# Deciding the bins on VectorE alone, so that TensorE's program is one loop

**Profiler page.** The page is one execution under the profiler, slowest core; times in us unless marked ns, Lnnn a source line. Parts: engine busy times, 40 slices in busy tenths (PEclk is TensorE's granted clock), DMA queues, the critical chain, the costliest instruction groups (busy, mean ns, idle before and its releaser), DMA issues.

```text
span 3731.8 us, 185928 instructions
## 1 busy us (share of the span) xinstructions
PE 3176.9 (85%) x80944; PEld 2447.0 (66%) x80944; DVE 3320.4 (89%) x5169; ACT 3320.3 (89%) x2818; POOL 0.9 (0%) x5
## 2 busy tenths in 40 slices
PE   6879898998889889798898889889798997989855
PEld 6867676776767667676676667667676776767611
DVE  8989999999989889899898989999898998989833
ACT  6679998998989889898898989999898998989866
POOL 0000000000000000000000000000000000000000
PEclk9999999999999999999999999999999999999966
DMA  3368787887878778787787878878787787878787
GB/s 122 112 167 243 230 237 226 223 239 219 243 206 236 225 212 239 205 237 226 213 239 213 246 205 229 226 226 242 204 238 225 221 236 200 242 213 228 211 200 180
DMA packets 259542, 810.44 MB, mean 217 GB/s; under 512 B 29312, under 2 KB 29696, under 8 KB 226432
## 3 DMA queue, kind: packets, MB, share of 16 engines
q1 hardware_dynamic: 259200, 806.05, 76.9%
HBM read 537.50 MB, written 268.44 MB: 216 GB/s over the span
## 4 chain that ended last, share of the span: by engine, by line
PE 32%; DVE 25%; issue 25%; ACT 17%; ACTq 1%; DVEq 0%; DMA 0%; SPq 0%
PE counts L521 17%; DVE onehot_h L389 8%; PE pre L560 7%; PE logit L575 7%; DVE onehot_l L389 7%; ACT gate L284 6%; ACT att L333 4%; ACT hidden L292 3%; DVE high L467 2%; DVE x L406 2%; DVE att L490 2%; ACT raw L300 2%; PE diag L533 1%; DVE quanta L456 1%; DVE low L454 1%
## 5 line engine op out<-in xcount | busy, mean ns | idle before, releaser
L521 PEld LDWEIGHTS counts<-onehot_l,onehot_h 128*128 128x128 fp8e5 x65536 | 1977.5, 99 | 303.4 <-issue 296.1
L521 PE MATMUL counts<-onehot_l,onehot_h 128*128 128x64 fp8e5 x65536 | 2044.2, 194 | 126.7 <-issue 91.1
L389 DVE TENSOR_SCALAR onehot_h<-high 128x2048 uint16<-128x2048 uint16 x2048 | 1292.4, 683 | 55.3 <-issue 32.6
L406 DVE TENSOR_TENSOR x<-x,gate 128x1024 f32<-128x1024 f32 x512 | 624.1, 1219 | 315.1 <-ACT gate L284 309.9
L560 PE MATMUL pre<-att,w_part 64*64 64x512 bf16 x6144 | 480.8, 415 | 401.9 <-DVE att L490 271.0
L292 ACT ACTIVATE hidden<-pre,norm 128x1024 f32<-128x1024 f32 x512 | 664.3, 1297 | 164.4 <-PE pre L560 163.0
L284 ACT ACTIVATE gate<-logit,norm 128x1024 f32<-128x1024 f32 x512 | 665.1, 1299 | 29.9 <-PE logit L575 29.4
L389 DVE TENSOR_SCALAR onehot_l<-low 128x2048 uint16<-128x2048 uint16 x1024 | 658.0, 686 | 0.0
L575 PE MATMUL logit<-hidden,w 64*64 64x512 f32 x4096 | 591.2, 647 | 3.5 <-ACT gate L284 1.4
L333 ACT ACTIVATE att<-x,edge 128x2048 int16<-128x2048 f32 x256 | 538.6, 2104 | 0.0
L300 ACT ACTIVATE raw<-counts 128x512 f32<-128x512 f32 x512 | 352.2, 688 | 198.1 <-PE counts L521 184.3
(11 more groups left out here) (39 smaller groups left out, 365.4 us busy)
## 6 DMA issues: line engine op xcount, KB each, us to landing
x<-in_x SPq DMA_DIRECT2D x256, 1024.0 KB, 5.8
x<-in_x SPq DMA_DIRECT2D x512, 512.0 KB, 6.5
out_y<-x SPq DMA_DIRECT2D x1024, 256.0 KB, 4.2
keys<-in_keys SPq DMA_DIRECT2D x1, 256.0 KB, 2.7
sel<-in_sel SPq DMA_DIRECT2D x1, 128.0 KB, 2.5
pick<-in_pick SPq DMA_DIRECT2D x1, 65.0 KB, 1.9
ident<-in_ident SPq DMA_DIRECT2D x1, 64.0 KB, 1.9
w_rest<-in_w1t SPq DMA_DIRECT2D x1, 32.0 KB, 1.9
```

What stands on the lines that cost most here:

```text
L389: return V.tensor_scalar(dst, src.rearrange("p (t u) -> p t u", u=U), abs(by), mask, op, ALU.bitwise_and)
L406: V.tensor_tensor(cols, cols, gate[s][:, :], ALU.mult).then_inc(s_product, 1)
L521: last = T.matmul(counts[h][:, WN * g:WN * (g + 1)], oh[:, WM * at:WM * (at + 1)], ol[:, WN * at:WN * (at + 1)], start=t % PACK == 0, stop ...
```

**Timings so far.**

- median of 3 runs: 3723.3 us (3719.13 to 3731.19)
- the profiled execution: 3733.79 us, its span 3731.8 us
- busy: TensorE matmul, VectorE, ScalarE: 85%, 89%, 89%
- chain that ended last: PE 32%, DVE 25%, issue 25%, ACT 17%
- PEld (L521 and L560) idle on "issue": 296.1 and 486.8 us
- VectorE (L389) idle on "issue": 32.6 us in 13 stretches
- the DVE ops of one decision: L432 twice, L438: 0.75 us together, 0.67 us
- spacing of steps while only the first pass runs (165 to 194 us): 9.7 us
- spacing of steps while only the second pass runs (3573 to 3583 us): 10.3 us
- instruction queues q8 and q14: 3.18 and 1.21 MB

**Reference program.**

```python
# x: (16, 64, 256, 256) fp32
flat = x.reshape(B * C, H * W)
in_range = (flat >= 0.0) & (flat <= 255.0)
idx = clip((flat * (256 / 255.0)).astype(int32), 0, 255)
hist = zeros((B * C, 256)).at[rows, idx].add(in_range)
dominant = hist.argmax(-1).reshape(B, C)            # one bin for each image and channel
att = (floor(x) != dominant[:, :, None, None])
a = relu(bn1(einsum('bchw,oc->bohw', att, conv1_w) + conv1_b))
a = sigmoid(bn2(einsum('bchw,oc->bohw', a, conv2_w) + conv2_b))
return x * a
```

**Patch.** TensorE's transpose and spreading matmuls of the decision are gone, and no pair is special any more: `pairs` runs one loop over almost the whole program. VectorE turns the 32x32 maxima itself, takes the bins as integers and writes `edge` in four pieces of 32 partitions, all in one place. For this the first pass loads the channels in another order (a step takes four channels of one half of the 64, the next step four of the other half). The second pass follows one step sooner.

```diff
-L_LOAD2 = 21
-L_HALVES = 22
-L_CONV = 23
-L_OUT = 24
+L_LOAD2 = 20
+L_HALVES = 21
+L_CONV = 22
+L_OUT = 23
@@ def pairs
-    with eng.Fori(4, many + 2) as r:
+    with eng.Fori(4, many + 3) as r:
         body(Pair(r, 4))
-    body(Pair(many + 2, many + 2, 1))
     body(Pair(many + 3, many + 3))
-    with eng.Fori(many + 4, 2 * many + 2) as r:
+    with eng.Fori(many + 4, end + 2) as r:
         body(Pair(r, many + 4))
-    if images > 2:
-        with eng.Fori(2, images) as n:
-            body(Pair(n * many + 2, 2 * many + 2, n))
-            with eng.Fori(3, many + 2) as r:
-                body(Pair(n * many + r, 2 * many + 3))
-    body(Pair(end + 2, end + 2, images))
+    body(Pair(end + 2, end + 2))
     with eng.Fori(end + 3, end + many + 3) as r:
         body(Pair(r, end + 3))
@@ SyncE
-                        src = x[ds(i * CH, CH), :].rearrange("c (p t) -> p c t", p=P)
+                        half, quad = (j - L_LOAD1) % 2, oc.o * 2 + (j - L_LOAD1) // 2
+                        row = (quad // DUETS) * C + (quad % DUETS) * CH + half * R
+                        src = x[ds(row, CH), :].rearrange("c (p t) -> p c t", p=P)
@@ ScalarE
-                            act.wait_ge(s_edge, oc.image)
+                            act.wait_ge(s_edge, oc.image * (P // R))
@@ VectorE, decide and j == 1
                         V.tensor_reduce(best[0:TROWS, :], sums[0:TROWS, :, :], axis=AX.X, op=ALU.max).then_inc(s_best, 1)
-                    if decide and j == 2:
-                        m2 = oc.image * 2 - 2
-                        dve.wait_ge(s_spread, oc.image)
-                        V.tensor_tensor(spread[:, :], bins, pick[:, P:P + SLOTS], ALU.mult)\
-                            .then_inc(s_edge2, 1)
-                        dve.wait_ge(s_edge2, m2 + 1)
-                        V.tensor_reduce(dom[:, :], spread[:, :], axis=AX.X, op=ALU.add).then_inc(s_edge2, 1)
-                        dve.wait_ge(s_edge2, m2 + 2)
+                        dve.wait_ge(s_best, oc.image)
+                        V.transpose(turned[:, :], best[:, :]).then_inc(s_turned, 1)
+                        dve.wait_ge(s_turned, oc.image)
+                        V.tensor_reduce(kmax[:, :], turned[:, :].rearrange("r (s m) -> r s m", s=SLOTS),
+                                        axis=AX.X, op=ALU.max).then_inc(s_kmax, 1)
+                        dve.wait_ge(s_kmax, oc.image)
+                        V.tensor_scalar(kbin[:, :], kmax[:, :], 255, 255, ALU.bitwise_and, ALU.bitwise_xor)\
+                            .then_inc(s_kbin, 1)
+                        dve.wait_ge(s_kbin, oc.image)
                         if oc.rep > QUADS + 1:
                             dve.wait_ge(s_halves, oc.image * ITEMS - ITEMS)
-                        V.tensor_scalar(edge[:, :], dom[:, :], -2.0, -0.5, ALU.mult, ALU.add).then_inc(s_edge, 1)
+                        for q in range(P // R):
+                            V.tensor_scalar(edge[R * q:R * (q + 1), :], kbin[:, q % 2:q % 2 + 1], -2.0, -0.5,
+                                            ALU.mult, ALU.add).then_inc(s_edge, 1)
@@ VectorE, decide and j == 1, later in the step
-                        dve.wait_ge(s_bestT, oc.image)
-                        V.tensor_reduce(kmax[:, :], turned[:, 0:TROWS]...)
-                        V.tensor_copy(kint[:, :], kmax[:, :]).then_inc(s_dec, 1)
-                        V.tensor_scalar(kbin[:, :], kint[:, :], 255, 255, ALU.bitwise_and, ALU.bitwise_xor)
-                        V.tensor_copy(kval[:, :], kbin[:, :]).then_inc(s_dec, 1)
@@ TensorE
-                    if oc.image is not None and j == 1:
-                        pe.wait_ge(s_best, oc.image)
-                        T.transpose(turned, best[:, :], ident[:, :]).then_inc(s_bestT, 1)
...
-                    if oc.image is not None and j == 1:
-                        pe.wait_ge(s_dec, oc.image * 4)
-                        T.matmul(bins, pick[0:R, 0:P], kval[:, :], start=True, stop=True).then_inc(s_spread, 1)
```

More of the change, by code:

```diff
@@ L86, with __init__ @@
 class Pair:
-    def __init__(self, r, rep, image=None):
-        self.r, self.rep, self.image = r, rep, image
+    def __init__(self, r, rep):
+        self.r, self.rep = r, rep
     def count(self, step, lag):
@@ L121, in pairs, with build @@
     body(Pair(end + many + 3, end + many + 3))
-def build(nc, x, w1t, w2r, par, ident_in, keys_in, pick_in, sel_in, gather_in, out, bin_scale):
+def build(nc, x, w1t, w2r, par, keys_in, sel_in, gather_in, out, bin_scale):
     fp32, bf16, fp16 = mybir.dt.float32, mybir.dt.bfloat16, mybir.dt.float16
@@ L151, in build @@
         sums = sb("sums", [P, R, NL * 4], fp32)
-        best = sb("best", [P, R], fp32)
-        kmax = sb("kmax", [R, SLOTS], fp32)
-        kint = sb("kint", [R, SLOTS], i32)
+        best = sb("best", [TROWS, R], fp32)
+        turned = sb("turned", [R, TROWS], fp32)
+        kmax = sb("kmax", [R, SLOTS], i32)
         kbin = sb("kbin", [R, SLOTS], i32)
-        kval = sb("kval", [R, SLOTS], fp32)
-        spread = sb("spread", [P, SLOTS], fp32)
-        dom = sb("dom", [P, 1], fp32)
         edge = sb("edge", [P, 1], fp32)
@@ L164, in build @@
         gate = [sb(f"gate{i}", [P, SUB], fp32) for i in range(2)]
-        ident = sb("ident", [P, P], fp32)
         keys = sb("keys", [P, R, NL * 4], fp32)
-        pick = sb("pick", [P, P + SLOTS], fp32)
         sel = sb("sel", [P, U, TROWS], fp32)
@@ L196, in build @@
         s_sums, s_key, s_best = sem("sums_ready"), sem("key_ready"), sem("best_ready")
-        s_bestT, s_dec, s_spread = sem("best_turned"), sem("bins_chain"), sem("bins_spread")
-        s_edge2, s_edge = sem("edge_chain"), sem("edge_ready")
+        s_turned, s_kmax, s_kbin, s_edge = sem("best_turned"), sem("kmax_ready"), sem("bins_ready"), sem("edge_ready")
         s_halves, s_att, s_conv1 = sem("halves_ready"), sem("att_ready"), sem("conv1_done")
@@ L203, in build @@
         block = ctx.enter_context(nc.Block())
-        SETUP = 17
+        SETUP = 14
         BIG, SMALL = 0, 1
-        turned, bins = totals[0:R, 64:64 + P], totals[:, 64 + P:64 + P + SLOTS]
         def buf2(step, lag):
@@ L224, in _ @@
         def _(sp):
-            for dst, src in ((ident, ident_in), (pick, pick_in), (w_rest, w1t), (w2, w2r), (params, par)):
+            for dst, src in ((w_rest, w1t), (w2, w2r), (params, par)):
                 sp.dma_start(dst[:, :], src).then_inc(consts_in, 16)
@@ L359, in _ @@
             both = params[:, :].rearrange("p (n k) -> p k n", n=2)
-            dve.wait_ge(consts_in, 16 * 8)
+            dve.wait_ge(consts_in, 16 * 6)
             link(V.tensor_scalar(norm[:, 0:2], both[:, 4, :], BN_EPS, None, ALU.add))
@@ L374, in _ @@
                     link(V.tensor_tensor(w_rest[:, :], w_rest[:, :], w_part[i][:, :], ALU.subtract))
-            link(V.memset(kmax[:, :], 0.0))
-            link(V.memset(best[:, :], 0.0))
-            link(V.memset(dom[:, :], 0.0))
             link(V.memset(edge[:, :], 0.0))
@@ L435, in body @@
                         dve.wait_ge(s_key, oc.image * 2)
-                        if oc.rep > QUADS + 1:
-                            dve.wait_ge(s_bestT, oc.image - 1)
                         V.tensor_reduce(best[0:TROWS, :], sums[0:TROWS, :, :], axis=AX.X, op=ALU.max).then_inc(s_best, 1)
-                    if decide and j == 2:
-                        m2 = oc.image * 2 - 2
-                        dve.wait_ge(s_spread, oc.image)
-                        V.tensor_tensor(spread[:, :], bins, pick[:, P:P + SLOTS], ALU.mult)\
-                            .then_inc(s_edge2, 1)
-                        dve.wait_ge(s_edge2, m2 + 1)
-                        V.tensor_reduce(dom[:, :], spread[:, :], axis=AX.X, op=ALU.add).then_inc(s_edge2, 1)
-                        dve.wait_ge(s_edge2, m2 + 2)
+                        dve.wait_ge(s_best, oc.image)
[7 more added lines that the diff above has]
+                        dve.wait_ge(s_kbin, oc.image)
                         if oc.rep > QUADS + 1:
                             dve.wait_ge(s_halves, oc.image * ITEMS - ITEMS)
-                        V.tensor_scalar(edge[:, :], dom[:, :], -2.0, -0.5, ALU.mult, ALU.add).then_inc(s_edge, 1)
+                        for q in range(P // R):
+                            V.tensor_scalar(edge[R * q:R * (q + 1), :], kbin[:, q % 2:q % 2 + 1], -2.0, -0.5,
+                                            ALU.mult, ALU.add).then_inc(s_edge, 1)
                     if prep:
@@ L468, in body @@
                                         ALU.logical_shift_left).then_inc(s_high, 1)
-                    if decide and j == 1:
-                        m4 = oc.image * 4 - 4
-                        dve.wait_ge(s_bestT, oc.image)
-                        V.tensor_reduce(kmax[:, :], turned[:, 0:TROWS].rearrange("r (s m) -> r s m", s=SLOTS),
-                                        axis=AX.X, op=ALU.max).then_inc(s_dec, 1)
-                        dve.wait_ge(s_dec, m4 + 1)
```

(9 more changed lines are left out.)

**After the run.** The kernel now needs 4.6% less time.

The changed kernel takes 3550.71 us (median of 4 runs, 3549.27 to 3557.19), beside 3721.22 us of the kernel before in the same series: a ratio of 0.9542, 95% interval [0.9518, 0.9566].

The account below looks back on a forecast made before the run. VectorE and ScalarE were taken to set the step, 12.76 us undisturbed. From 3723 us, 190 us (12.7 us over 15 images) and about 7 us for lag came off: 3526 us, range 3485 to 3590.

Parts of the forecast that it names:

- TensorE's stops: Around the decision, TensorE halts 2.35 and 3.19 us inside matmul runs; read as late instructions, they should go with one loop body.
- What stays in each image: VectorE's extra work at each decision plus VectorE's and ScalarE's special bodies: together about 6 us an image left.
- the 18.7 us: Loss per image around the decision: 222.9 us an image against sixteen undisturbed steps of 12.76 us, 204.2 us.
- The busy work of a decision: On VectorE: two keyed additions and first maximum, about 1.5 us; turn, second maximum, bin and edge writes, about 1.4 us.
- the seven small operations: VectorE's turn, second maximum, bin and four edge writes at the decision, priced like the 172 ns reduction: about 1.4 us.
- VectorE's own stop: VectorE's issue waits, with its special body remaining: 32.6 us in all, some 2.5 us an image, expected to stay.
- The saved step of lag: A first-pass step (9.7 us) and a second-pass step (10.3 us) become one joint step of 12.76 us: about 7 us gained.
- The strongest case against: TensorE's stalls stay; VectorE's one-piece chain delays each image about 2 us: about 3746 us; chance given to slower: 0.02.

**Why the prediction was right in its direction and too high in its gain.**

The prediction said 3526 us (3485 to 3590); 3550.71 us was measured. The time lies in the range, but the gain was forecast as 197 us and is 170.5 us.

**The cause was right: TensorE's stops came from a second body.** The prediction read the matmul stops that no releaser explains as late instructions: in every image TensorE left its loop for a special copy of the loop's body (a pair of steps) and came back. This is shown. With nothing but one identical copied pair put back in each image, with no job of the decision in it, the changed kernel took 3699.09 us, 148 us more than its 3550.71 and most of the 170.5 us gained. With two copies it took 3836.18 us. With the same loops nested around a single body it took 3550.85 us. Over the same 212 us the instruction queue q8 moved 11 packets before the change, none after it, 10 with one copied pair and 21 with two; from one decision to the next it was 12, none, 12 and 22.

The Trainium skill, "Runtime: NRT & Kernel Launch", section "Instruction fetch mechanics", says that TensorE holds 128 KiB of instructions, refilled in blocks of 16 KiB, and that a taken branch to a page outside the present two has to fetch it first. The block size agrees with the trace (3.18 MB in 194 packets, 16.4 KB each). The last point does not hold here: one copied pair brings 12 packets an image for two changes of body and two copied pairs 22 for four, so a body is about five or six blocks long, and a loop that jumps back over such a body ran an image without one packet of q8. An estimate with that page's 128 KiB: one body of 82 to 98 KB fits and two of 164 KB or more do not, as the runs behaved.

**What stays in each image was put too low.** The prediction took the 18.7 us by which an image was longer than sixteen undisturbed steps, left about 6 us of them for VectorE's work at the decision and its special body, and so gained 12.7 us. After the change an image takes 211.9 us; sixteen undisturbed steps are 204.3 us, so 7.6 us stay and 11.0 us are gained (222.9 to 211.9 us), 167 us by the two traces instead of 190. The busy work of a decision was sized well (1.5 + 1.4 us), in part by luck: the seven small operations at the 172 ns that it named give 1.2 us, and they take 1.4 us with the time between them. This timeline of VectorE after the change shows it (start us, duration us):

```profile
1686.53 0.75 DVE L418 SCALAR_TENSOR_TENSOR sums<-sums,keys 32x256 f32<-32x256 f32 x2
1687.31 0.67 DVE L422 TENSOR_REDUCE best<-sums 32x32 f32<-32x512 f32 x1
1688.02 0.20 DVE L424 STREAM_TRANSPOSE turned<-best 32x32 f32<-32x32 f32 x1
1688.25 0.17 DVE L426 TENSOR_REDUCE kmax<-turned 32x2 int32<-32x32 f32 x1
1688.46 0.16 DVE L429 TENSOR_SCALAR kbin<-kmax 32x2 int32<-32x2 int32 x1
1688.75 0.67 DVE L435 TENSOR_SCALAR edge<-kbin 32x1 f32<-32x1 int32 x4
1689.45 0.69 DVE L441 TENSOR_SCALAR low<-quanta 128x2048 uint16<-128x2048 uint16 x1
...
1697.68 0.68 DVE L465 TENSOR_SCALAR att<-att 128x2048 bf16<-128x2048 uint16 x1
```

From the first keyed addition to the next ordinary instruction are 2.92 us. But the step that follows is longer by 16.67 - 12.77 = 3.9 us. All of VectorE's later work in the decision's step moves back, and TensorE waits 3.86 us for `att`, where the waits for it in the steps beside were 1.21 and 0.37 us. It then starts at half clock: the granted clock was 1.00 from 1689 to 1694 us, with TensorE busy throughout, and 0.56 between 1698 and 1701 us, most of it at the lower level of 1.2 GHz, and the twelve matmuls of `pre` took 1.49 us where they otherwise took 0.84. ScalarE waited in turn.

Most of the rest of an image's 7.6 us are two steps some way ahead of the decision, here of 14.19 and 14.70 us:

```profile
1617.31 0.60 ACT L289 ACTIVATE raw<-counts 128x512 f32<-128x512 f32 x1 [0.87 <-issue]
1619.07 2.50 DVE L375 TENSOR_SCALAR onehot_h<-high 128x2048 uint16<-128x2048 uint16 x4 [2.00 <-issue]
1630.63 1.49 PE L535 MATMUL pre<-att,w_part 64*64 64x512 bf16 x12 [3.11 <-DVE att L465]
```

There VectorE and ScalarE stop on "issue" for 2.00 and 0.87 us, and in the later of the two steps TensorE waits 3.11 us for `att`. That the stops come from the special bodies which the programs of VectorE and ScalarE still have is a reading; no run changed those programs. The prediction had counted 2.5 us for this by VectorE's own stop alone. In both places it was the stop on one engine that was counted, and not the step that it stretched.

**Where the missing 27 us lie.** Of the 197 us forecast, 190 were for the images and 7 for the second pass that follows one step sooner (the lag). By the two traces the images gave 23 us less than forecast (167 us), and the stretches ahead of the first and behind the last decision gave 16.6 us, about 10 more. The other 13 us or so come from the starting point: the loss of 18.7 us an image was read in an execution of 3733.79 us, 12.6 us above the median of 3721.22 us, and then taken off a median.

**The saved step of lag was forecast as 7 us, and none of it is seen.** The prediction put two steps, one of each pass alone, against one joint step. With the old lag back in the changed kernel, and `edge` written one step later, the time was 3548.37 us; its runs spread from 3537.11 to 3559.01 us, so a few us either way stay open. In its trace the stretch after the last decision was 10.7 us longer (183.0 beside 172.3 us), but the mean image 0.8 us shorter (211.1 beside 211.9 us): 11.8 us in all, which cancels it. The earlier second pass needs the whole decision in one step, in front of VectorE's other work. At the second to the fourteenth decision the steps were then longer than undisturbed ones by 4.1 us on average, and by 3.0 us with the old lag and `edge` written a step later. Lag and writes were changed together, so which of them makes this difference is not shown.

**The strongest case against was half present.** It said that the stops come from elsewhere and stay, and that the chain in one piece on VectorE costs about 2 us an image. The stops went. The chain in one piece does cost: the step behind it is 3.9 us longer.

**What stays open.** The changed kernel with one copied pair is still faster than the kernel before (ratio 0.9921 [0.9892, 0.9949]), by 27.4 us in the traces. About half of that, 13.4 us, lies after the last decision (187.6 beside 174.2 us), the stretch that grew by 10.7 us when the old lag was put back. The other half lies in the images (223.0 beside 222.1 us each): in the removed transposes and spreading matmuls, in the new order of the decision, or in the other bodies of TensorE's program. No run separates them.

**What to carry to other kernels.**

If an engine stops inside a straight run of its own instructions and the profile names no releaser, look at the instruction queues over the same stretch and at what the program branches to: an identical second body cost about 10 us here each time that a long loop was left for it and entered again. Loop nesting over one body was free here. A rare special case may be better placed on an engine whose program has a body of its own for it already, as VectorE's had: its `onehot_h` sat idle on "issue" for 32.6 us before and 30.0 us after. And price a small insertion by the step that it stretches, not by its busy time.

**What was not expected.**

In the kernel with one copied pair the stops do not stand at the two changes of body alone: stops of 5.11, 1.46, 1.54 and 2.30 us are spread over 52 us, and the 12 packets of q8 that go with the copy and the loop's own body start between 1734.9 and 1801.0 us.

The step lost more than VectorE's work took: 2.9 us on VectorE were followed by a wait of 3.86 us on TensorE and, with the lower clock after that idle time, by a step 3.9 us longer.

In one trace of each kernel, two effects of 10.7 and 11.8 us cancelled. Only the period and the last stretch, read apart, show them both.
